# Two GpSimd additions of a constant replaced by one VectorE instruction at the end of each image of a mixer stage

**Profiler page.** One profiled execution on the slowest core, in us unless ns is written; L12 is line 12 of the kernel. 1 busy time (PEld: TensorE's weight loads), 2 busy tenths in 40 slices (PEclk: granted clock), 3 DMA queues, 4 the chain that ended last, 5 costly groups with the idle time before them and its releaser, 6 DMA issues. The chain is left out here.

```text
span 5036.8 us, 71665 instructions
## 1 busy us (share of the span) xinstructions
PE 4744.4 (94%) x23730; PEld 2080.6 (41%) x23730; DVE 3504.7 (70%) x4720; ACT 3999.9 (79%) x5028; POOL 2676.7 (53%) x1847
## 2 busy tenths in 40 slices
PE   4999999959999999999999899999999999996899
PEld 2444444414444444444444344444444444442344
DVE  5777777557777777777777677777777777775554
ACT  2677766648888888888888788888888888885565
POOL 0344444366556655665566666656665666563332
PEclk8999999969999999999999999999999999998999
DMA  2111110034454555455545645455545554554332
GB/s 41 36 60 40 39 39 29 20 59 62 74 76 73 75 74 76 73 75 74 76 73 74 92 78 74 73 76 75 74 73 76 75 75 73 76 74 91 80 78 58
DMA packets 2194310, 338.62 MB, mean 67 GB/s; under 512 B 2176289, under 2 KB 2188865, under 8 KB 2188865
## 3 DMA queue, kind: packets, MB, share of 16 engines
q1 hardware_dynamic: 2192448, 318.47, 39.6%
q10 hardware_dynamic: 1792, 19.27, 1.4%
HBM read 49.74 MB, written 39.22 MB: 18 GB/s over the span
## 5 line engine op out<-in xcount | busy, mean ns | idle before, releaser
L1075 POOL TENSOR_TENSOR nu<-x,y 128x812 f32<-128x812 f32 x600 | 1155.5, 1926 | 1306.8 <-ACT y L1031 1306.1
L967 PE MATMUL pu<-nu,mb 128*64 128x406 f32 x4800 | 952.6, 514 | 20.1 <-DVE h L1149 20.1
L967 PE MATMUL pr<-h,ma 128*64 128x406 f32 x4800 | 933.2, 507 | 38.4 <-DVE nu L1142 19.2
L1149 DVE TENSOR_TENSOR h<-h,pu 128x406 f32<-128x406 f32 x1200 | 638.7, 574 | 470.0 <-PE pu L972 456.3
L972 PE MATMUL pu<-nu,mb 128*64 128x406 f32 x4800 | 949.9, 513 | 0.0
L972 PE MATMUL pr<-h,ma 128*64 128x406 f32 x4800 | 930.9, 505 | 0.0
L1142 DVE SCALAR_TENSOR_TENSOR nu<-pr,nu 128x812 f32<-128x812 f32 x600 | 602.8, 1005 | 469.9 <-POOL nu L1075 459.6
L1027 ACT ACTIVATE y<-pr,cst 128x812 f32<-128x812 f32 x600 | 558.9, 931 | 313.3 <-PE pr L972 313.3
L1137 DVE SCALAR_TENSOR_TENSOR pr<-pr,y 128x812 f32<-128x812 f32 x600 | 602.8, 1005 | 7.0 <-ACT y L1031 7.0
L1029 ACT ACTIVATE y<-y,cst 128x812 f32<-128x812 f32 x600 | 583.6, 973 | 19.6
L1043 ACT ACTIVATE nu<-nu 64x812 f32<-64x812 f32 x600 | 549.7, 916 | 47.7 <-DVE nu L1142 33.4
(11 more groups left out here) (168 smaller groups left out, 5120.1 us busy)
## 6 DMA issues: line engine op xcount, KB each, us to landing
h<-h SPq DMA_DIRECT2D x1152, 210.2 KB, 4.9
xb_scratch<-xp SPq DMA_DIRECT2D x8, 1218.0 KB, 8.2
x<-xb_scratch SPq DMA_DIRECT2D x64, 152.2 KB, 7.3
ha_scratch<-hs SPq DMA_DIRECT2D x64, 152.2 KB, 3.3
ha<-ha_scratch SPq DMA_DIRECT2D x8, 1218.0 KB, 12.2
xin<-in_x ACTq DMA_DIRECT2D x8, 1176.0 KB, 7.2
x<-in_x SPq DMA_DIRECT2D x8, 1176.0 KB, 8.7
x_scratch<-x SPq DMA_DIRECT2D x8, 1176.0 KB, 5.6
```

The lines of the kernel that those rows point to most:

```text
L967: nc.tensor.matmul(banks[half, i], middle(i)[:, half], moving(i, 0), start=True, stop=True, skip_group_check=True)
L1075: P.tensor_tensor(nu[:, (b * PAIRS + k) % NUB, :, :, 0:IA], x[:, b, pair(k)].rearrange("p g (j i) -> p g j i", i=IA), y[:, (b * PAIRS + k) ...
L1149: V.tensor_tensor(item, item, pu[:, i, 0:NA].rearrange("p (j w) -> p j w", w=ROW), ALU.mult).then_inc(update_used, 1)
```

**Old kernel.**

| | before |
|---|---|
| median of 3 runs | 5053.09 us |
| lowest and highest | 5040.03 and 5055.12 us |
| the profiled execution's own time | 5038.52 us |
| its span in the profile | 5036.8 us |
| TensorE busy | 4744.4 us (94%) |
| ScalarE busy | 3999.9 us (79%) |
| VectorE busy | 3504.7 us (70%) |
| GpSimd busy | 2676.7 us (53%) |

**Computes.**

```python
EPS = 1e-06
# block 1: conv mixer, linear attention, MLP (L0), then block 2:
x_norm = layernorm_cf(x, g1, b1)
x = x + nnmf_conv(jnp.maximum(x_norm, EPS), Wc)

def nnmf_conv(x, w):
    ...
    x = x / jnp.maximum(x.sum(axis=1, keepdims=True), EPS)
    ...
    def step(h, _):
        recon = conv2d(h, wt, HEADS)
        nu = x / jnp.maximum(recon, EPS)
        h = h * conv2d(nu, wp, HEADS)
        h = h / jnp.maximum(h.sum(axis=1, keepdims=True), EPS)
        return (h, None)
    h, _ = lax.scan(step, h, None, length=ITERS)
    return h
```

**Modification.** GpSimd's two additions of EPS to `xr` (the first chunk against a constant tile, the six others in one instruction) are taken out. VectorE does all seven chunks with one instruction, in place, as the last instruction of its body for an image: behind the seven pairs of `newton` for `sum` (and behind `products` of the next image, which stand after the fourth of them). It waits for the seventh `sum` product, as GpSimd did. GpSimd now waits for that instruction, and then, as before, for the last reciprocal, ahead of its eight multiplications.

```diff
                 def blocks(b):
-                    pool.wait_ge(full["sum"], NCH * b + NCH)
-                    first = chunk(xr, 0)
-                    nc.gpsimd.tensor_tensor(first, first, const(Wt, "eps").broadcast_to([C, N]), ALU.add).then_inc(xr_lifted, 1)
-                    rest = xr[:, N:]
-                    nc.gpsimd.tensor_scalar(rest, rest, EPS, None, ALU.add).then_inc(xr_lifted, 1)
-                    pool.wait_ge(xr_lifted, 2 * b + 2)
+                    pool.wait_ge(xr_lifted, b + 1)
                     pool.wait_ge(sum_z, NCH * b + NCH)
...
                                sum_t, n).then_inc(sum_z, 1)
                         if front and c == 3:
                             products(b + 1, front)
+                    dve.wait_ge(full["sum"], NCH * b + NCH)
+                    V.tensor_scalar(xr, xr, EPS, None, ALU.add).then_inc(xr_lifted, 1)
```

**Forecast.** The prediction took VectorE and TensorE to bound seven image ends and GpSimd the last; +6 - 3.6 gave about +2.5 us, too small to measure. It forecast 5055 us, between 5041 and 5064.

**Effect.** New time over old: 1.004, so close to no change.

| | before | changed |
|---|---|---|
| median of 9 runs | 5051.47 us | 5069.48 us |
| lowest and highest | 5040.03 and 5055.12 us | 5062.85 and 5070.8 us |
| the profiled execution's span | 5036.8 us | 5067.9 us |
| TensorE busy | 4744.4 us | 4767.0 us |
| GpSimd busy | 2676.7 us | 2616.2 us |

The ratio is 1.004, 95% interval 1.0032 to 1.0048: slower, by about 18 us. The traced execution of before lies at the fast end of its runs, so the spans differ by more (31.1 us). Of these, 23.9 us arise up to the last store of `mix`, which is issued at 1060.76 us before and at 1084.61 us after; the part behind `mix` is 7 us longer in the trace, but from its first instruction it takes between 3970 and 3977 us in all traces of this study, without a relation to what was changed. The profile before has 118.2 us for an image of `mix`, the changed one 122.9 us.

A forecast was written before the change was run, and what follows sets the result against it.

The forecast's parts named there:

- the shorter 96 x 96 instruction counts nothing: Ends of images in the mixer: VectorE's 0.88 us instruction may shorten, but ScalarE sets the next start, so nothing was counted.
- term of +6: The seven image ends before the last in the mixer: TensorE waits about 0.9 us at each, +6 us in sum.
- 0.9 us of overrun, which TensorE then waits: Seven image ends: VectorE's new 1.84 us fill its 1.02 us idle gap and overrun it; TensorE has no slack.
- -3.6 us behind the last image: Behind the mixer's last image GpSimd is the path; its multiplications and the next stage start about 3.6 us earlier.
- The counter-case: Image ends: the added wait keeps TensorE's clock low for longer, some 3 us an image, about 5070 us; slower had chance 0.05.

**Why the forecast of no change was wrong.**

The kernel became 0.4% slower (5069.48 us against 5051.47). The forecast was 5055 us, within 0.3%, between 5041 and 5064.

**The main cause.** At the end of an image TensorE now waits 2.5 us for a PSUM bank, that of the third `num` product, which VectorE hands back late, and behind this wait its granted clock is at 0.50 for 6 us, in a stretch where TensorE sets the pace. The way from the end of one image into the next became 3.5 us longer: from the start of VectorE's 96 x 96 instruction (the last of `products`) to the next `xin` load it is 22.64 us against 19.10, at six of the seven ends. That the clock takes it was shown directly: with three matmuls in that wait whose results nobody uses the bank came as late as ever, the clock stayed at 1.00, the stretch took 19.5 us, and the kernel took 1.0009 of the time of before in place of 1.004.

**Both halves of the change make the wait.** The wait was 1.2 to 1.4 us before, at the ends where the clock was up ahead of it. Taking GpSimd's additions away lengthened it to 1.93 us (all additions left out: 1.0004 of the time of before, with 5.6 us gained at the end included); VectorE's lateness adds 0.6 us, to 2.53. With VectorE late alone, held up by a maximum over 1600 elements and with GpSimd's additions kept, the kernel took 1.0007. Neither figure is clear of noise. With both together, the maximum and no addition at all, it took 1.0035 (1.0021 to 1.0049), against 1.0011 if the two only added up. And one GpSimd instruction of 0.93 us put back into the changed kernel brought it to 0.9996: the clock then fell behind the earlier wait for the 96 x 96 instruction, 1.2 to 1.4 us long, and was back at 1.00 behind the third `num`.

**The step "the shorter 96 x 96 instruction counts nothing" failed**, and it is the one that turned the result. The prediction had seen that VectorE's short instruction meets GpSimd's first addition and might shorten, and had judged rightly that ScalarE sets the next start of VectorE. The instruction did shorten, from 0.88 to 0.26 us, and VectorE's next start didn't move. But it also releases TensorE, which started 0.7 us sooner, had nothing to gain from it, and waited longer for the third `num` instead. Where the instruction stayed at 0.98 us, the late VectorE cost some 5 us in all, near the forecast term of +6.

**The step "0.9 us of overrun, which TensorE then waits" was mis-sized in its effect.** The gap of 1.02 us and the 1.84 us of the new instruction leave 0.8 us of overrun, and measured it was smaller still: the first `qa` came 8.47 us behind the start of the 96 x 96 instruction, against 7.87 before, 0.6 us. What follows from it was taken as the overrun alone, at full clock; measured were 3.5 us an end. It was also read at one end only, where TensorE had no wait left; at three others of the kernel before TensorE already waited 1.2 to 1.4 us for the bank. The term of +6 us was about +22 (18 us in all and the 3.9 us gained at the end).

**The step "-3.6 us behind the last image" was right.** From the last reciprocal to the first multiplication it is 1.78 us against 5.64: 3.86 us less. The new instruction took 1.78 us, forecast 1.84; with the forecast's own rows (1042.36 plus 1.84, against 1048.00) the gain is 3.8 us, not 3.6.

**The counter-case named the clock, at a chance of 0.05.** The prediction named an added wait that keeps TensorE's clock low for longer, at 3 us an image and about 5070 us, and gave no row for so small a chance. The time came out there, and the clock's part of an end was 3.1 us (22.6 us against 19.5 with the wait filled). That the time fits is in part luck: the clock didn't stay low for longer, it fell at another place, and VectorE's lateness, the only cause of the wait that the forecast knew, cost some 5 us by itself. The other half of the wait came from the shorter 96 x 96 instruction, which the forecast had counted as nothing. Where TensorE had waited 2.5 us, 0.50 was granted behind the wait, and with the wait filled 1.00. The Trainium skill's page "TensorE: Matmul & The Clock Gate", Part 1, says that the clock is gated by how busy TensorE has been recently, and these two traces agree.

**What stays open.** How long a wait is doesn't settle alone whether the clock falls behind it. Behind waits of 1.20 to 1.37 us for the 96 x 96 instruction it fell at four of the seven ends of the kernel before and not at the others; behind waits of 1.93 to 2.03 us for the third `num`, with the addition left out or in two pieces, it fell at ten ends of eleven. Behind 2.5 us it fell at all twelve, in the changed kernel and in the one with the maximum and no addition.

The changed kernel also has a second slow stretch, between 18 and 9 us ahead of the 96 x 96 instruction, where TensorE works the queries, in six of seven images; the kernel before has it in four, and the changed kernel with the GpSimd instruction put back in none. By windows, the kernel before in one image without it and one with it,

```profile
331.00:337.00 6.00, 5.50 (x14) 2.20 (x14) 0.00 (x0) 5.97 (x9) 0.00 (x0) 1.00 0.00 0
449.00:455.00 6.00, 5.82 (x11) 2.45 (x12) 0.00 (x0) 5.18 (x9) 0.00 (x0) 0.72 0.00 0
```

and the changed kernel in the same two images:

```profile
331.00:337.00 6.00, 5.74 (x11) 2.42 (x12) 0.00 (x0) 4.48 (x8) 0.00 (x0) 0.72 0.00 0
454.00:460.00 6.00, 5.79 (x11) 2.38 (x12) 0.00 (x0) 4.43 (x8) 0.00 (x0) 0.72 0.00 0
```

The work is the same, the clock isn't. From the `xin` load to the next 96 x 96 instruction it is 98.6 us in images without it and 99.5 to 100.4 us in those with it (five images of each kernel, the second to the sixth; three of them have it before, all five after). It makes about 1 us of the 4.8 us by which an image became longer (122.9 us from one 96 x 96 instruction to the next, against 118.2). It is behind the same wait of 1.70 us in both kernels; why the clock falls there in every image from the second on in the changed kernel, and only in some images before, was not settled.

**What to carry to other kernels.**

Work moved off an engine also moves everything that it was holding up: look for instructions of other engines that shorten when it goes, and ask whom they release and what that engine then waits for. Where TensorE waits ahead of a stretch that it paces, price the wait with the clock behind it and not at its own length: here 0.7 us more head start and 0.6 us more lateness cost 3.5 us at six of the seven ends. Put a new VectorE instruction where VectorE already idles; in two pieces the same addition cost nothing that could be measured (ratio 0.9999).

**What the runs showed of the hardware.**

- More work made the changed kernel faster, twice: three matmuls whose results nobody uses (1.0009 in place of 1.004), and one GpSimd addition into a dead buffer (0.9996).
- What a slow clock costs depends on where it falls. In the kernel before, three slow pairs of matmuls (1.2 to 1.7 us in place of 0.92) in the stretch where ScalarE sets the pace cost 0.2 us (19.1 us against 18.9 at ends without them); in the changed kernel four slow pairs a few microseconds later cost about 3 us.
- Behind the same wait of 1.94 us for the third `num`, with the addition in two pieces, the clock fell at five ends and stayed at 1.00 at the sixth; the difference was 1.7 us (20.6 us against 18.9).
- A VectorE instruction of 96 x 96 elements took 0.98 us beside a GpSimd addition that had started 0.02 us earlier, and 0.26 us without it, while VectorE's two-input instructions with one input in PSUM stayed at 0.62 us beside GpSimd's 6.98 us one.
